# Value weights split in halves for context chunks 1 and 2, and the first context loads issued by ScalarE

### What is the reference?

```python
x = x + tanh(g_xattn[0]) * attention(layernorm(x), ctx, ctx, mask)   # 32 query heads, 8 key heads, size 128
x = x + tanh(g_ffn[0]) * ffn(layernorm(x))                           # base linear + 8 low-rank experts
# in attention:
q = rope(query @ Wq); k = rope(ctx @ Wk); v = ctx @ Wv
logits = 30 * tanh(q @ k.T * 0.0884 / 30), masked; weights = softmax(logits)
attn = (weights @ v) @ Wo
```

### What was edited?

The split of Wv chunks 1 and 2 on ScalarE and VectorE is done in two column halves each, as that of chunk 0 already was; TensorE waits for the half that it reads. The loads keep their units: chunks 1 and 2 are still one load each. The loads of the first two context parts (chunk 0 and chunk 1) are issued by ScalarE, ahead of its first conversion, instead of SyncE. All other orders stay.

```diff
--- before.py
+++ after.py
@@ -108,6 +108,7 @@
 
 CTX_PARTS = ((0, 1), (1, 2)) + tuple((c, c + 2) for c in range(2, DC, 2))
 WV_UNITS = ((0, 0, D // 2), (0, D // 2, D)) + tuple((c, 0, D) for c in range(1, DC))
+WV_SPLITS = tuple((c, a, a + D // 2) for c in range(3) for a in (0, D // 2)) + tuple((c, 0, D) for c in range(3, DC))
 
 OUT_PARTS = (((0, 512), (512, 1024)), ((0, 512), (512, 768), (768, 1024)))
 LEAD = 6
@@ -124,6 +125,11 @@
     c, a, b = WV_UNITS[u]
     first = (c * D + a) * P
     return wv_units[first:first + (b - a) * P].rearrange("(p d) -> p d", p=P)
+
+
+def wv_splits_through(c, end):
+
+    return sum((cs, b) <= (c, end) for cs, _, b in WV_SPLITS)
 
 
 def at_least(eng, sem, value):
@@ -299,13 +305,14 @@
             def load_piece(n):
 
                 if n - NRAW < K0:
-                    sp.wait_ge(wv_lo, CPP * (n - NRAW + 1) + 1)
+                    sp.wait_ge(wv_lo, wv_splits_through(CPP * (n - NRAW + 1) - 1, D))
                 else:
                     sp.wait_ge(w_lo, split_count(n - NRAW))
                 sp.dma_start(raw[:, n % NRAW, :], w_pieces[n - K0, :, :]).then_inc(raw_in[n % NRAW], 16)
 
             for i, (c0, c1) in enumerate(CTX_PARTS):
-                sp.dma_start(ctx_raw[:, c0:c1, :], ctx_unit(ctx_units, i)).then_inc(ctx_in[i], 16)
+                if i >= 2:
+                    sp.dma_start(ctx_raw[:, c0:c1, :], ctx_unit(ctx_units, i)).then_inc(ctx_in[i], 16)
                 for u, (c, a, b) in enumerate(WV_UNITS):
                     if c0 <= c < c1:
                         cols = slice((c % CPP) * D + a, (c % CPP) * D + b)
@@ -378,15 +385,20 @@
 
         @block.scalar
         def _(act):
+            for i, (c0, c1) in enumerate(CTX_PARTS[:2]):
+                act.dma_start(ctx_raw[:, c0:c1, :], ctx_unit(ctx_units, i)).then_inc(ctx_in[i], 16)
+
             def context_high(i):
                 cs = slice(*CTX_PARTS[i])
                 act.wait_ge(ctx_in[i], 16)
                 nc.scalar.activation(ct[:, 0, cs, :], ctx_raw[:, cs, :], ACT.Copy).then_inc(ct_hi, 1)
 
-            def wv_high(u):
-                c, a, b = WV_UNITS[u]
+            def wv_high(j):
+                c, a, b = WV_SPLITS[j]
                 i, cols = c // CPP, slice((c % CPP) * D + a, (c % CPP) * D + b)
-                act.wait_ge(wv_in[u], 16)
+                for u, (cu, first, end) in enumerate(WV_UNITS):
+                    if cu == c and first <= a < end:
+                        act.wait_ge(wv_in[u], 16)
                 nc.scalar.activation(piece(V0 + i, 0)[:, cols], raw[:, i, cols], ACT.Copy, scale=WS).then_inc(wv_hi, 1)
 
             def piece_high(n):
@@ -466,9 +478,9 @@
 
             for i, (c0, c1) in enumerate(CTX_PARTS):
                 context_high(i)
-                for u, (c, _, _) in enumerate(WV_UNITS):
+                for j, (c, _, _) in enumerate(WV_SPLITS):
                     if c0 <= c < c1:
-                        wv_high(u)
+                        wv_high(j)
             piece_high(K0)
             v_high(0)
             v_high(1)
@@ -556,10 +568,10 @@
             def scaled_low(low, src, scale, high, low_set):
                 nc.vector.scalar_tensor_tensor(low, src, scale, high, ALU.mult, ALU.subtract).then_inc(low_set, 1)
 
-            def wv_low(u):
-                c, a, b = WV_UNITS[u]
+            def wv_low(j):
+                c, a, b = WV_SPLITS[j]
                 i, cols = c // CPP, slice((c % CPP) * D + a, (c % CPP) * D + b)
-                dve.wait_ge(wv_hi, u + 1)
+                dve.wait_ge(wv_hi, j + 1)
                 scaled_low(piece(V0 + i, 1)[:, cols], raw[:, i, cols], WS, piece(V0 + i, 0)[:, cols], wv_lo)
 
             def piece_low(n):
@@ -683,9 +695,9 @@
             done[0] += 1
             for i, (c0, c1) in enumerate(CTX_PARTS):
                 context_low(i)
-                for u, (c, _, _) in enumerate(WV_UNITS):
+                for j, (c, _, _) in enumerate(WV_SPLITS):
                     if c0 <= c < c1:
-                        wv_low(u)
+                        wv_low(j)
             fill_mask()
             piece_low(K0)
             dve.wait_ge(x_in, 16)
@@ -850,7 +862,7 @@
                     part = [c0 <= c < c1 for c0, c1 in CTX_PARTS].index(True)
                     pe.wait_ge(ct_lo, part + 1)
                     for k in range(2):
-                        pe.wait_ge(wv_lo, k + 1 if c == 0 else c + 2)
+                        pe.wait_ge(wv_lo, wv_splits_through(c, D // 2) if (c, 0, D // 2) in WV_SPLITS and k == 0 else wv_splits_through(c, D))
                         for t in range(T):
                             rows = slice(t * P, (t + 1) * P)
                             cols = slice(col0 + 512 * k, col0 + 512 * k + 512)
```

### Where does the old version spend its time?

How to read it: one execution, slowest core, us unless ns; L and a number is a source line. 1 busy time by engine, 2 the same in 40 slices (tenths; PEclk the granted TensorE clock), 3 DMA queues, 4 the chain that set the end, 5 groups by cost and what they waited for, 6 DMA issues and landing times.

```text
span 326.6 us, 5017 instructions; the slowest of 8 cores (297.6 to 326.6 us)
## 1 busy us (share of the span) xinstructions
PE 315.5 (97%) x1963; PEld 202.9 (62%) x1963; DVE 244.9 (75%) x339; ACT 212.9 (65%) x360; POOL 10.1 (3%) x12
## 2 busy tenths in 40 slices
PE   8699999999999999999999999999999899969996
PEld 3244788888878567577577667766544344435565
DVE  2587588799996897687777899999877462995441
ACT  4553385699966986786786998979986325720100
POOL 0010100000000000000000000000000000044100
PEclk9988888888888888888889999999999999989999
DMA  7998947525586795783773985978989889700011
GB/s 168 316 331 272 369 137 254 167 97 78 175 243 111 235 191 81 255 181 68 255 194 66 252 201 80 266 176 183 231 200 269 284 233 335 264 0 0 2 64 66
DMA packets 43096, 60.01 MB, mean 184 GB/s; under 512 B 34752, under 2 KB 35392, under 8 KB 37824
## 3 DMA queue, kind: packets, MB, share of 16 engines
q1 hardware_dynamic: 43072, 59.68, 67.5%
HBM read 50.24 MB, written 1.05 MB: 157 GB/s over the span
## 4 chain that ended last, share of the span: by engine, by line
PE 73%; DMA 11%; DVE 8%; ACT 5%; issue 1%; SPq 1%; POOL 0%; ACTq 0%; DVEq 0%
PE psum L835 24%; PE psum L836 24%; PE psum L837 24%; DMA raw<-w_pieces 6%; DVE w_s L557 4%; DMA raw<-wv_units 3%; DMA pt_s<-p_s 2%; ACT w_s L396 2%; PE psum L901 1%; ACT e_s L446 1%; DVE p_s L663 0%; ACT p_s L456 0%; SPq L312 0%; SPq L308 0%; DVE e_s L645 0%
## 5 line engine op out<-in xcount | busy, mean ns | idle before, releaser
L557 DVE SCALAR_TENSOR_TENSOR w_s<-raw,w_s 128x2048 f16<-128x2048 f32 (+2 forms) x49 | 101.2, 2069 | 22.1 <-ACT w_s L396 14.8
L396 ACT ACTIVATE w_s<-raw 128x2048 f16<-128x2048 f32 x40 | 76.1, 1903 | 19.6 <-DMA raw<-w_pieces 19.5
L837 PE MATMUL psum<-xt_s,w_s 128*128 128x256 f16 x256 | 75.5, 295 | 0.0
L835 PE MATMUL psum<-xt_s,w_s 128*128 128x256 f16 x256 | 75.5, 295 | 0.0
L836 PE MATMUL psum<-xt_s,w_s 128*128 128x256 f16 x256 | 75.5, 295 | 0.0
L835 PE MATMUL psum<-w_s,o_s 128*128 128x512 f16 x128 | 50.4, 394 | 0.6 <-DVE o_s L557 0.6
L836 PE MATMUL psum<-w_s,o_s 128*128 128x512 f16 x128 | 50.4, 394 | 0.0
L837 PE MATMUL psum<-w_s,o_s 128*128 128x512 f16 x128 | 50.2, 392 | 0.0
L446 ACT ACTIVATE e_s<-e_s,row_bias 128x256 f32<-128x256 f32 x64 | 31.5, 495 | 0.0
L835 PEld LDWEIGHTS psum<-xt_s,w_s 128*128 128x128 f16 x256 | 27.0, 105 | 4.9
L836 PEld LDWEIGHTS psum<-xt_s,w_s 128*128 128x128 f16 x256 | 27.0, 105 | 4.9
(11 more groups left out here) (111 smaller groups left out, 486.4 us busy)
## 6 DMA issues: line engine op xcount, KB each, us to landing
raw<-w_pieces SPq DMA_DIRECT2D x40, 1024.0 KB, 9.0
raw<-wv_units SPq DMA_DIRECT2D x7, 512.0 KB, 10.5
x_s<-x SPq DMA_DIRECT2D x1, 1024.0 KB, 15.7
ctx_raw<-ctx_units SPq DMA_DIRECT2D x3, 256.0 KB, 9.8
out_x<-x_s SPq DMA_DIRECT2D x3, 256.0 KB, 2.1
ag_raw<-gate_a SPq DMA_DIRECT2D x1, 548.0 KB, 7.2
raw<-wv_units SPq DMA_DIRECT2D x2, 256.0 KB, 4.3
bt_raw<-b_up SPq DMA_DIRECT2D x1, 512.0 KB, 8.6
```

What stands on the lines that cost most here:

```text
L396: nc.scalar.activation(piece(n, 0), raw[:, n % NRAW, :], ACT.Copy, scale=WS).then_inc(w_hi, 1)
L557: nc.vector.scalar_tensor_tensor(low, src, scale, high, ALU.mult, ALU.subtract).then_inc(low_set, 1)
L835: mm(dst, st_hi, mv_hi, start=start, stop=False)
L837: return mm(dst, st_lo, mv_hi, start=False, stop=stop)
```

### What were the times without the change?

| | |
|---|---|
| time, median of 2 runs | 328.48 us (326.6 and 330.36) |
| the profiled execution: time / span of the slowest core | 328.36 us / 326.6 us |
| spans of cores 0 to 3 | 324.9, 324.0, 320.4, 326.6 us, granted clock 0.904 to 0.908 |
| spans of cores 4 to 7 | 301.6, 303.0, 303.2, 297.6 us, granted clock 0.987 to 1.0 |
| busy share of the span on core 3 | TensorE 97%, VectorE 75%, ScalarE 65%, GpSimd 3% |
| SyncE's first issues on core 3 (start, duration in us) | context 0 at 0.74 (0.39), Wv 0 at 1.19 and 1.66, context 1 at 2.12 (0.43), Wv 1 at 2.59, context 2 at 3.07 (0.43), Wv 2 at 3.54 |

### What happened to the run time?

Change in run time: -5.7%.

| | before | changed |
|---|---|---|
| median of all executions | 328.98 us (10: 326.09 to 332.77) | 325.91 us (11: 306.66 to 327.46) |
| executions under 315 us | none | 3 of 11: 310.26, 308.50, 306.66, one after the other |
| median of the others | 328.98 us (10) | 325.94 us (8) |

The measured ratio is 0.943, 95% interval 0.934 to 0.952: it sets the three executions of the changed kernel in which no core ran long at a lower granted clock against ten of the kernel before that all ended above 326 us. In the other executions pairs of cores were at a granted clock of 0.81 for about half of the span or more. "Held" means this from here on, and "free" means a core, or a whole execution, without it. Among the executions above 315 us the ratio is 0.991 (0.985 to 0.998, by resampling the medians).

What follows compares the result with a forecast made beforehand. TensorE was taken as bound by Wv's arrival; halving (0.96 us) and queue (0.4 us) start chunk 1 about 1.4 us earlier and chunk 2 1.5 us, giving 328.5 - 1.5 = 327.0 us, range 322.5 to 330.5.

Steps and rivals of the forecast that it cites:

- That the time before was the time of this kernel: Whole kernel: 328.5 us was the starting time, from which the gain of 1.5 us was subtracted.
- the free case: Cores 0 to 3 granted the clock of cores 4 to 7: near 303 us; faster by over 2% had chance 0.07.
- That splitting chunks 1 and 2 of Wv in halves shortens the first wait: TensorE's 2.34 us wait ahead of chunk 1: first half ready at about 10.95 instead of 11.91, 0.96 us less.
- That issuing two context loads from ScalarE lands Wv 0.4 us earlier: SyncE's queue: Wv chunks 1 and 2 issued 0.8 us earlier, about half, 0.4 us, counted as earlier landing.
- the sum: Start of the Wv chunks: chunk 1 about 1.4 us earlier, chunk 2 near 13.6 instead of 15.11, 1.5 us gained.
- the other side: Slower case: first Wv half lands later, TensorE gets the lower clock earlier; costs about 2 us, ends at 330.5.
- That 1.5 us would be gained: Wv chunk 2 on TensorE: starts near 13.6 instead of 15.11, and chunk 3 follows without a new wait.
- That the gain reaches the end nearly whole, at 327.0 us: After the Wv chunks: core 3's TensorE has no idle time for long, so 328.5 - 1.5 = 327.0 us.
- the row of a held core: Core 3's profile after the Wv chunks: TensorE busy 125.00 of 125.00 us at granted clock 0.83.

### Why was the prediction wrong?

The main cause of the measured 0.943 is the clock that the chip granted in the executions compared, not the work that the change saves. In some executions pairs of cores are held at a granted clock of 0.81 for about half of the span or more and end 20 to 25 us after the others; in "free" executions none is. The three executions of the changed kernel that the ratio rests on were free (306.66 to 310.26 us, clocks 0.98 to 1.00 on all cores), the ten of the kernel before all ended above 326 us. Both kernels ran again on two chips, called the second and the third; the comparison that gave 0.943 is called the first. The kernel before, unchanged, was free on the third chip in 12 of 43 executions, at 302.94 to 307.39 us, and had a median of 325.38 us in the rest; so it reaches such times without the change. Over all comparisons free executions were 12 of 72 for the kernel before and 3 of 27 for the changed one. With the weights multiplied by zero, which keeps every instruction and load, both kernels ran free in 19 of 20 executions and took 304.71 us before and 304.92 us changed: a ratio of 1.001, 0.995 to 1.006.

- **That the time before was the time of this kernel.** This is the step that failed for the measured ratio. I took 328.5 us as what the kernel needs and let the range end at 322.5. I had seen that cores 0 to 3 ran at 0.90 of the clock and ended 17 to 29 us after cores 4 to 7, and wrote that with the same clock on all cores the time would be near 303. What failed is the weight that I gave to it: the free case was left out of the range and had a chance of 0.07. With the kernel before it occurred in 12 of 43 executions on the third chip and in none of 46 on the second, over the four kernels run there. What decides that an execution is free is not known; what the weights hold is one part of it.
- **That splitting chunks 1 and 2 of Wv in halves shortens the first wait.** Right. In the changed kernel chunk 1 started at 10.79 us instead of 12.05, chunk 2 at 13.37 instead of 15.11. With this part of the change alone TensorE's waits for Wv up to 20 us fell from 1.34 to 0.40 us on the mean of 8 cores, and the free cores ended 0.5 us earlier (0.1 to 1.0).
- **That issuing two context loads from ScalarE lands Wv 0.4 us earlier.** Right in size for chunk 2, but with a price that the sum lacked. With this part of the change alone ScalarE took up chunk 1 0.20 us and chunk 2 0.50 us earlier (means of 8 cores), and the second half of chunk 0 0.67 us later, with a new wait of 0.71 us ahead of it on one core; TensorE's waits were 1.20 us against 1.34. The prediction had feared, as a way to the other side, that the first half would land later; that half was taken up earlier (4.59 us instead of 4.96), and it was the second that came late. The DMA engines were busy for 0.97 to 1.03 of the time between 12 and 16.4 us, before and after, so a second queue had little to gain; that this is the reason is argued, not shown.
- **That 1.5 us would be gained.** Somewhat over-sized, and taken from one core. Core 3 waited 2.34 us ahead of chunk 1, but core 0 of the same profile 1.08 us and core 4 0.96 us. At the first key matmul, behind the values, the gain was 0.74 us with zero weights (29.39 instead of 30.13 us, mean of 8 cores), and 1.2 and 1.3 us on the free cores of two other pairs of profiles, 0.1 us on those of a third.
- **That the gain reaches the end nearly whole, at 327.0 us.** This is the step of the mechanism that failed, in two ways. On free cores a part is lost: behind the values TensorE needs the key and query pieces of the weight stream, and these land no earlier (with zero weights the second key piece is taken up at 32.95 us instead of 32.69). The loads come at 260 to 330 GB/s there, TensorE idles 1.68 us instead of 0.92 between 28 and 60 us, and at the first query matmul the two kernels are level, 43.28 and 43.22 us. I had read the row of a held core and took it for what would happen on all. Not all is lost: over all executions the free cores ended 1.1 us (second chip), 1.0 us (third chip) and 0.7 us (zero weights) earlier on average. On held cores, which make the time, TensorE never waits between 28 us and the end on the second chip, and the gain was handed on as I had said, 0.83 us of it up to 104 us; but these cores had a lower granted clock with the change (0.886 against 0.891 over 8 and 18 executions) and ended at 325.6 us against 325.4. So there the missing term was the clock.
- **The other side.** The prediction had it that a TensorE which waits less is held earlier, at a cost of about 2 us. On the second chip core 4 was at full clock from 14 to 20 us before and on the lower clock in that stretch with the change, and the lower mean clock just told cost about as much as the change gained, not more. Whether fewer waits are the cause of the lower clock is open. In the first comparison it was the other way round: core 3 was held from 16 us before and from 42 us with the change.

The lower clock itself. Held stretches show a granted clock of 0.81, which is neither of the two levels 1.2 and 2.4 GHz (0.50 and 1.00). With real weights 15 of the 99 executions of the two kernels were free of it, with zeros in their place 19 of 20. The Trainium skill, TensorE: Matmul & The Clock Gate, "Seeing it yourself", tells of a peak-current limiter that takes a die to 13/16 of its clock (0.8125) and that all-zero operands do not trip. The level agrees with the 0.81 of these stretches and the dependence on data with 19 of 20. The page also has the whole die taken once a third core of it is busy, and kept there while the load lasts. The traces differ: in the changed kernel's first profile cores 2 and 3 were held under the same load as cores 0 and 1 of their die at 0.99, and in the free executions all eight cores ran at 0.98 to 1.00 to the end. By that rule every core here would have been at 0.81 to the end in every execution. The one execution in which this happened to a whole die took 351.5 us, so the rule would put both kernels near that time; the measurement decides. The page says this of all-zero operands, and here only the weights were zero and 1 of 20 executions was still held.

Open: in the first comparison the held executions of the changed kernel were 0.9% under those of before (325.94 against 328.98 us, 0.985 to 0.998). On the second chip they were level (1.001, 0.996 to 1.003), on the third too (1.003, 0.992 to 1.018). A gain on held cores of that size was not repeated, and I have no run that shows why the first comparison had it. Nor can 3 of 27 and 12 of 72 tell whether the change alters the share of free executions; on the third chip it was 12 of 43 against none of 8, in the first comparison none of 10 against 3 of 11.

### What carries over to other kernels?

Before a time is called a kernel's time, read spans and granted clocks of all cores: where some cores end 20 us after others at 0.90 of the clock, the time is a mixture, and a ratio compares like with like only if the kernels were in the same condition. Multiplying by zeros gave both kernels the full clock in 19 of 20 executions and a spread of some 5 us, which makes two orders of work comparable. A gain of 1 us is lost in the time of the slowest of 8 cores, with medians known to 0.3 to 0.6%; the mean span of all free cores over 8 to 43 executions of each kernel showed it. A wait removed at the start can come back at the next load that does not move; look for it in the trace of a core that is not held. On a held core it can be handed on and still be given back by a lower clock.

### What was not expected of the hardware?

- Cores are held in pairs (0 and 1, 2 and 3, and so on), on one die or on both, and often the neighbouring pair of the same die runs the same work at 0.99.
- The way of holding differs between chips: in the first comparison core 3 of the kernel before was at 0.81 in one long stretch from 16 to 175 us and at full clock behind it; on the second chip the clock of cores 4 to 7 went up and down all through (below).
- A wait of 2.61 us ahead of chunk 1 on core 5 of the kernel before (first profile) was followed by more than its own loss: the granted clock was 0.50, the 1.2 GHz level, from 13 to 15 us (below, first line), while cores 1 and 3 with waits of 2.70 and 2.34 us kept 1.00. The changed kernel's cores all had 1.00 from 12 to 16.4 us in its first profile.
- VectorE's first addition `ra<-ra,rb` behind the first logits starts after an idle time of 0.51 or 0.52 us on all 40 profiled cores of kernels without the halves, and of 0.10 us on all 40 with them, at the same place of the order. Its cause is open.
- Once, with the changed kernel on the third chip, a whole die was held throughout: 351.5 us, clocks 0.815 to 0.819 on cores 4 to 7 and 0.99 to 1.00 on cores 0 to 3.

Core 5 of the kernel before in the first comparison (length, busy PE, clock, DMA share, GB/s), then core 4 of it on the second chip, by stretch:

```profile
13.00:14.00 1.00, 1.00 (x4) 0.50 1.07 387
```

```profile
44.00:48.00 4.00, 4.00 (x39) 3.58 (x38) 3.90 (x6) 2.38 (x3) 0.00 (x0) 1.00 0.28 94
60.00:70.00 10.00, 10.00 (x79) 8.29 (x77) 9.34 (x16) 9.83 (x20) 0.00 (x0) 0.81 0.26 101
70.00:80.00 10.00, 10.00 (x86) 8.63 (x85) 9.28 (x13) 9.94 (x19) 0.00 (x0) 0.91 0.63 146
60.00:185.00 125.00, 125.00 (x887) 91.57 (x885) 110.23 (x157) 109.45 (x210) 0.00 (x0) 0.88 0.65 177
185.00:320.00 135.00, 135.00 (x744) 74.09 (x742) 91.94 (x132) 70.16 (x114) 7.71 (x4) 0.91 0.54 159
```
